# The hand-over of the segment maxima with exchanged matmul operands, in a graph network's attention stages

### Which function is being tuned?

```python
def gat_layer(x, src, dst, W, a_src, a_dst, bias, heads, out_ch):
    n = x.shape[0]
    xW = (x @ W).reshape(n, heads, out_ch)
    alpha_s = jnp.sum(xW * a_src, axis=-1)
    alpha_d = jnp.sum(xW * a_dst, axis=-1)
    e = jax.nn.leaky_relu(alpha_s[src] + alpha_d[dst], SLOPE)
    m = jax.ops.segment_max(e, dst, num_segments=n)
    w = jnp.exp(e - m[dst])
    z = jax.ops.segment_sum(w, dst, num_segments=n)
    alpha = w / z[dst]
    out = jax.ops.segment_sum(xW[src] * alpha[:, :, None], dst, num_segments=n)
    return out.reshape(n, heads * out_ch) + bias
h = jax.nn.elu(gat_layer(x, src, dst, W1, a_src1, a_dst1, b1, 4, 64))
return gat_layer(h, src, dst, W2, a_src2, a_dst2, b2, 1, 256)
```

### What does the change do?

The product that hands the maxima to the nodes exchanges its operands. Before, each of the 4 one-hot blocks (128 x 128) was the weights and its 16 (4 heads) or 4 (1 head) columns of ends streamed. Now the ends are the weights, laid out in blocks with zeros around them (64 or 16 columns), and the one-hot (128 columns) streams; the 4 products accumulate in one PSUM region of 64 or 16 rows (`hand_over`). ScalarE copies it to SBUF (`hand_out`), and one product with the identity turns it (`best_of`). The ends and the one-hots are made one step earlier, six one-hots are kept instead of four, `top_of` comes ahead of `gap_of` in VectorE's turn, and the unread products are gone.

```diff
--- before.py
+++ after.py
...
     by_act = GROUP // 2
+    EH, HOT = GROUP * 4 * H, 6
...
-        onehot = sb("onehot", [P, 4, GROUP * P])
+        onehot = sb("onehot", [P, HOT, GROUP * P])
...
-        ends = sb("ends", [P, 2, GROUP, 4, H])
+        ends = sb("ends", [P, 2, 5 * EH])
+        by_end = sb("by_end", [EH, 2, P])
         best, cand, over, grown, drop = (sb(x, [P, 2, H]) for x in ("best", "cand", "over", "grown", "drop"))
...
-        small_ps = [ph.psum(f"small_ps{u}", [P, 512]) for u in range(2)]
+        small_ps, handed_ps = ([ph.psum(f"{x}{u}", [P, 512]) for u in range(2)] for x in ("small_ps", "handed_ps"))
         best_ps, look_ps = ([small_ps[u][:, cols(x, 256)] for u in range(2)] for x in range(2))
-        spare_ps = ph.psum("spare_ps", [P, 512])
         sums_ps = [ph.psum(f"sums_ps{u}", [P, 512]) for u in range(4)]
...
@@ -2008,6 +2007,12 @@
                     act.wait_ge(looked, j - 1)
                 act.activation(hot_t[:, j % 2, :], dist[:, j % 2, :], ACT.Relu, bias=1.0, scale=-1.0).then_inc(hots, 1)
 
+            def hand_out(j):
+                act.wait_ge(handed, j + 1)
+                if j >= 2:
+                    act.wait_ge(maxed, j - 1)
+                act.copy(by_end[:, j % 2, :], handed_ps[j % 2][0:EH, 0:P]).then_inc(handed_out, 1)
+
             def factor_of(j):
                 act.wait_ge(drops, j + 1)
                 if j >= 4:
@@ -2030,13 +2035,15 @@
                 ins.then_inc(act_weighed, 1)
 
             act.wait_ge(cleared, 1)
-            for j in range(-4, STEPS):
+            for j in range(-5, STEPS):
+                if exists(j + 3):
+                    hand_out(j + 3)
                 if exists(j):
                     weigh(j)
                 if exists(j + 1):
                     factor_of(j + 1)
-                if exists(j + 4):
-                    terms_of(j + 4)
+                if exists(j + 5):
+                    terms_of(j + 5)
                 if exists(j + 3):
                     hot_t_of(j + 3)
                 if exists(j + 1):
@@ -2052,7 +2059,7 @@
                 if j >= 4:
                     pe.wait_ge(added, j - 3)
                 for k in range(GROUP):
-                    ins = pe.matmul(sums_ps[j % 4][:, 0:W], onehot[:, j % 4, cols(k, P)],
+                    ins = pe.matmul(sums_ps[j % 4][:, 0:W], onehot[:, j % HOT, cols(k, P)],
                                     weighed[:, j % 2, k, :, :].rearrange("p h c -> p (h c)"),
                                     start=(k == 0), stop=(k == GROUP - 1))
                 ins.then_inc(products, 1)
@@ -2068,32 +2075,33 @@
                                     start=True, stop=True)
                 ins.then_inc(looked, 1)
 
-            def best_of(j):
+            def hand_over(j):
+
                 pe.wait_ge(onehots, j + 1)
                 pe.wait_ge(ends_made, j + 1)
                 if j >= 2:
+                    pe.wait_ge(handed_out, j - 1)
+                for k in range(GROUP):
+                    ins = pe.matmul(handed_ps[j % 2][0:EH, 0:P], ends[:, j % 2, cols(k, EH)],
+                                    onehot[:, j % HOT, cols(k, P)], start=(k == 0), stop=(k == GROUP - 1))
+                ins.then_inc(handed, 1)
+
+            def best_of(j):
+                pe.wait_ge(handed_out, j + 1)
+                if j >= 2:
                     pe.wait_ge(bests, j - 1)
-                for k in range(GROUP):
-                    ins = pe.matmul(best_ps[j % 2][:, cols(k, 4 * H)], onehot[:, j % 4, cols(k, P)],
-                                    ends[:, j % 2, k, :, :].rearrange("p q h -> p (q h)"), start=True, stop=True)
-                ins.then_inc(maxed, 1)
-
-            def stream(n):
-
-                some = mem.iota[:, :].bitcast(BF16)
-                for _ in range(n):
-                    pe.matmul(spare_ps[:, :].rearrange("p (a n) -> p a n", a=2), some[:, 0:P],
-                              some.unsqueeze(1).broadcast_to([P, 2, 2 * P]), start=True, stop=True)
-
-            for j in range(-3, STEPS):
+                pe.matmul(best_ps[(j + 1) % 2][:, 0:EH], by_end[:, j % 2, :], mem.ident[0:EH, 0:EH], start=True, stop=True
+                          ).then_inc(maxed, 1)
+
+            for j in range(-4, STEPS):
                 if exists(j):
                     sum_of(j)
                 if exists(j + 2):
                     look_up(j + 2)
-                stream(STREAMED // 2)
                 if exists(j + 3):
                     best_of(j + 3)
-                stream(STREAMED // 2)
+                if exists(j + 4):
+                    hand_over(j + 4)
 
         @block.vector
         def _(dve):
@@ -2125,7 +2133,7 @@
                 u = j % 2
                 if part == 0:
                     dve.wait_ge(maxed, j + 1)
-                    dve.tensor_reduce(best[:, u, :], best_ps[u][:, 0:GROUP * 4 * H].rearrange("p (x h) -> p h x", h=H),
+                    dve.tensor_reduce(best[:, u, :], best_ps[1 - u][:, 0:EH].rearrange("p (x h) -> p h x", h=H),
                                       AX.X, ALU.max).then_inc(bests, 1)
                 dst = att.pair[:, bass.ds(whole.at(j)[0], 1), 0:H].rearrange("p t h -> p (t h)")
                 top = att.pair[:, bass.ds(whole.at(j)[0], 1), H:2 * H].rearrange("p t h -> p (t h)")
@@ -2167,8 +2175,9 @@
                 if part == 3:
                     dve.wait_ge(backs, j + 1)
                     if j >= 2:
-                        dve.wait_ge(maxed, j - 1)
-                    dve.tensor_tensor(ends[:, u, :, :, :],
+                        dve.wait_ge(handed, j - 1)
+                    dve.tensor_tensor(ends[:, u, :].rearrange("p (k c) -> p k c", k=GROUP)[:, :, 0:4 * H]
+                                      .rearrange("p k (q h) -> p k q h", h=H),
                                       back[:, u, 0:GROUP * H].rearrange("p (k h) -> p k h", h=H).unsqueeze(2)
                                       .broadcast_to([P, GROUP, 4, H]),
                                       marks.last[:, bass.ds(whole.at(j)[1], GROUP), :].unsqueeze(3)
@@ -2182,10 +2191,9 @@
 
             def onehot_of(j):
                 dve.wait_ge(rels, j + 1)
-                if j >= 4:
-                    dve.wait_ge(products, j - 3)
-                    dve.wait_ge(maxed, j - 3)
-                dve.tensor_tensor(onehot[:, j % 4, :].rearrange("p (k n) -> p k n", n=P),
+                if j >= HOT:
+                    dve.wait_ge(products, j - HOT + 1)
+                dve.tensor_tensor(onehot[:, j % HOT, :].rearrange("p (k n) -> p k n", n=P),
                                   mem.iota[:, :].unsqueeze(1).broadcast_to([P, GROUP, P]),
                                   rel[:, j % 4, :].unsqueeze(2).broadcast_to([P, GROUP, P]), ALU.is_equal
                                   ).then_inc(onehots, 1)
@@ -2217,20 +2225,22 @@
                     dve.tensor_tensor(into, into, sums_ps[j % 4][:, 0:W], ALU.add).then_inc(added, 1)
 
             dve.memset(terms[:, :, :], 0.0).then_inc(cleared, 1)
-            for j in range(-4, STEPS + 1):
+            dve.memset(ends[:, :, :], 0.0).then_inc(cleared, 1)
+            dve.wait_ge(cleared, 2)
+            for j in range(-5, STEPS + 1):
                 if exists(j):
                     weigh(j)
-                if exists(j + 4):
-                    rel_of(j + 4)
-                chains = [(gap_of, j + 1, 4), (top_of, j + 2, 6), (end_of, j + 3, 4)]
+                if exists(j + 5):
+                    rel_of(j + 5)
+                chains = [(top_of, j + 2, 6), (gap_of, j + 1, 4), (end_of, j + 4, 4)]
                 for part in range(6):
                     for of, n, parts in chains:
                         if exists(n) and part < parts:
                             of(n, part)
                     if part == 1 and exists(j - 1):
                         add(j - 1)
-                if exists(j + 3):
-                    onehot_of(j + 3)
+                if exists(j + 4):
+                    onehot_of(j + 4)
 
 
 def finish(nc, mem, e, att, x_kept, out):
```

More of the change, by code:

```diff
@@ L1684, in _ @@
             over_pairs(dve, step)
-STREAMED = 4
 class Attention:
@@ L1934, in attend @@
         key_loaded = [sem(f"key_loaded{r}") for r in range(DEEP)]
-        (cleared, arrived, freed, term_ins, dists, hots, rels, onehots, turns, scans, backs, ends_made, maxed,
+        (cleared, arrived, freed, term_ins, dists, hots, rels, onehots, turns, scans, backs, ends_made, handed, handed_out, maxed,
          bests, cands, overs, growns, drops, raised, looked, scores, lows, gaps, cuts, factors, weights,
@@ L1938, in attend @@
             sem(x) for x in ("cleared", "arrived", "freed", "term_ins", "dists", "hots", "rels", "onehots", "turns",
-                             "scans", "backs", "ends_made", "maxed", "bests", "cands", "overs", "growns", "drops",
+                             "scans", "backs", "ends_made", "handed", "handed_out", "maxed", "bests", "cands", "overs", "growns", "drops",
```

### What does the profiler show before the change?

One profiled execution on the slowest core, in us unless ns is written; L12 is line 12 of the kernel. 1 busy time (PEld: TensorE's weight loads), 2 busy tenths in 40 slices (PEclk: granted clock), 3 DMA queues, 4 the chain that ended last, 5 costly groups with the idle time before them and its releaser, 6 DMA issues. The chain is left out here.

```text
span 10538.5 us, 147001 instructions
## 1 busy us (share of the span) xinstructions
PE 7300.8 (69%) x30834; PEld 5184.6 (49%) x30834; DVE 5132.1 (49%) x19230; ACT 2933.3 (28%) x8312; POOL 6326.3 (60%) x6501
## 2 busy tenths in 40 slices
PE   0770356688566688677745667867888888699996
PEld 0330244443344443466634454334567777477774
DVE  8337122310245410244442345875367777667776
ACT  0220000012000012000023333444467777355553
POOL 4777777767777767777757774011066555076652
PEclk8885688898777888788977788987989999789998
DMA  1220233344455444444433332000144433154443
GB/s 46 100 99 1 63 103 101 101 136 144 148 162 168 143 133 145 133 124 123 127 97 103 100 102 80 14 9 7 43 140 130 119 110 102 43 153 137 128 119 101
DMA packets 640715, 1090.26 MB, mean 103 GB/s; under 512 B 241840, under 2 KB 321744, under 8 KB 638992
## 3 DMA queue, kind: packets, MB, share of 16 engines
q0 software_dynamic: 275968, 646.67, 22.0%
q1 hardware_dynamic: 364048, 435.89, 12.9%
HBM read 863.36 MB, written 218.68 MB: 103 GB/s over the span
## 5 line engine op out<-in xcount | busy, mean ns | idle before, releaser
L865 POOL DMA_INDIRECT rel_sum_rows<-rel_table,packed x2352 | 2352.2, 1000 | 753.8 <-issue 715.6
L908 PE MATMUL rel_sum_sums_ps<-rel_sum_rows,rel_sum_onehot 128*128 x5856 | 1790.8, 465 | 1419.1 <-ACTq L829 1229.4
L908 PEld LDWEIGHTS rel_sum_sums_ps<-rel_sum_rows,rel_sum_onehot 128*128 128x128 f32 x5856 | 1311.8, 233 | 1810.9 <-issue 1592.0
L607 PE MATMUL rel_product_ps<-rel_w,rel_turned 128*128 128x512 f32 (+1 forms) x3000 | 1272.9, 582 | 306.1 <-DVE rel_out L629 156.7
L1979 POOL DMA_INDIRECT x_nodes<-rows,packed x784 | 775.9, 990 | 645.3 <-POOLq L74 237.7
L1979 POOL DMA_INDIRECT x_nodes<-head_rows,packed x784 | 771.5, 984 | 638.1 <-SPq L1971 324.7
L955 DVE TENSOR_TENSOR acc<-acc,rel_sum_sums_ps 128x256 f32 (+1 forms) x732 | 308.1, 421 | 1686.0 <-PE rel_sum_sums_ps L908 1684.9
L607 PEld LDWEIGHTS rel_product_ps<-rel_w,rel_turned 128*128 128x128 f32 x3000 | 589.5, 201 | 951.6 <-issue 631.4
L2055 PE MATMUL attend_sums_ps<-attend_weighed,attend_onehot 128*128 128x260 f32 (+1 forms) x3904 | 1031.1, 411 | 30.2 <-issue 16.9
L668 POOL DMA_INDIRECT slots<-packed,dst_bucket x784 | 783.8, 1000 | 362.7 <-issue 249.3
L865 POOL DMA_INDIRECT mean_sum_rows<-table,packed x784 | 781.3, 996 | 329.5 <-issue 234.0
(11 more groups left out here) (335 smaller groups left out, 11360.4 us busy)
## 6 DMA issues: line engine op xcount, KB each, us to landing
rel_table<-rel_out SPq DMA_DIRECT2D x600, 256.0 KB
x_nodes<-key_rows SPq DMA_DIRECT2D x392, 256.0 KB
rel_sum_key_row<-key_rows SPq DMA_DIRECT2D x196, 256.0 KB
rel_sum_rows<-rel_table,packed POOLq DMA_INDIRECT x2352
rel_sum_erow<-edge_rows SPq DMA_DIRECT2D x196, 132.0 KB
rel_edge_rows<-in_attr SPq DMA_DIRECT2D x98, 256.0 KB
slots<-packed,dst_bucket POOLq DMA_INDIRECT x784, 2.1
edge_rows<-rel_edge_rows,src_bucket POOLq DMA_INDIRECT x784
```

What stands on the lines that cost most here:

```text
L607: ins = pe.matmul(self.product_ps[c][:, 0:n], self.turned[u][:, cols(k, P)], self.w[:, k, c * 512:c * 512 + n], start=(k == 0), stop=(k == 1))
L865: pool.indirect_dma_start(rows[:, n % (DEEP * GROUP), 0:D], None, table, bass.IndirectOffsetOnAxis(at.packed[:, n, 0:1], 0)).then_inc(land ...
L908: ins = pe.matmul(sums_ps[j % 4][:, 0:width], onehot[:, j % HOTS, cols(k, P)], rows[:, bass.ds(first + k, 1), :].rearrange("p a c -> p (a ...
```

### What were the times without the change?

| | |
|---|---|
| time, median of 3 executions | 10563.33 us (10555.22 to 10577.23) |
| profiled execution: time, span | 10540.21 us, 10538.5 us |
| mean granted TensorE clock over the span | 0.842 |
| busy in the span: PE, DVE, ACT, POOL | 69%, 49%, 28%, 60% |
| granted clock in 8200 to 8500 us (first `attend`), 9700 to 10000 us (second) | 0.95, 0.94 |
| `best_of` products, L2077, from 7900 us on | x3607 weight loads; VectorE's L2128, which reads them, idled 180.3 us for them over 207 steps of 4 heads and 215.7 us over 244 steps of one head |
| `stream` products, L2085, from 7900 us on | x1827, 389 ns each, 560.5 us busy |

### What was expected?

The attend stages would be bound by a new TensorE-ScalarE loop, 6.7 and 5.6 us a step, 490 us more; with half of the risks taken, 10563 + 540 = about 11100 us, range 10850 to 11380.

### Did it help?

The edit cost 13.6% of the run time.

| | before | after |
|---|---|---|
| median time | 10559.27 us (4 runs) | 11991.42 us (4 runs, 11975.62 to 12000.52) |
| span of the profiled execution | 10538.5 us | 11997.7 us |
| mean granted TensorE clock over the span | 0.842 | 0.75 |
| PE busy, in the whole span | 7300.8 us | 8128.8 us |
| DVE, ACT busy | 5132.1, 2933.3 us | 5156.1, 2968.1 us |

The ratio is 1.136, 95% interval [1.133, 1.139]: 1432 us slower. VectorE and ScalarE are busy for about as long as before (within 1.2%); TensorE is busy 828 us longer with fewer instructions (29834 instead of 30834).

The account below looks back on a forecast made before the run.

Parts of the forecast that it names:

- The loop: Attend stages: TensorE waits while ScalarE copies and weighs; steps of 6.7 and 5.6 us, 490 us more.
- TensorE's own turn: Attend step: sum 1.9 us, lookup 0.9 to 1.05, turning product about 0.25, hand-over about 0.95, about 4.1 us together.
- ScalarE's part: Attend step: copy about 0.3 us, weighing 2.02 or 0.91 us, about 0.3 us for hand-offs.
- the clock: First attend stage: if it falls to 0.85 or so, 4.1 us becomes 4.6 and 120 us more are lost.
- risks of 120 and 100 us: 120 us if the first stage's clock falls; 100 us if the 0.43 us before the lookup stays; half taken.
- The way to the other side: Attend stages: wait hides behind other work, 4.5 and 4.2 us a step, saving 390 us, 10175 us; chance of faster 0.07.

### Why was the prediction right in its way and wrong in its size?

**What caused the outcome.** The forecast was 11100 us, 540 more than before, in a range up to 11380. The changed kernel takes 11991 us, 1432 more than before (10559), because ScalarE's turn begins with the copy of the handed maxima, ahead of the weighing. TensorE makes those maxima last in its turn, and its next product needs the weighed rows, so the two engines take turns instead of overlapping. Moved behind the weighing, with everything else of the change kept, the same copy gives 10506.6 us, 0.4% faster than the kernel before (ratio 0.9964 [0.9950, 0.9978]). Of the 1432 us, the waiting at full clock is 391 us and the lower clock that comes with it 1041 us.

**The loop was read right.** The forecast said that TensorE would stand still in every step while ScalarE copies and weighs, and put a step at 6.7 and 5.6 us at full clock, 490 us more in all. With unread products filling just that wait, and a clock of 1.00, the steps took 6.5 and 5.3 us in the timeline (6.5 and 5.4 by the windows' counts) and the kernel 10938.6 us, which is 391 us more. TensorE's own turn came out at 1.83 + 0.88 + 0.36 + 1.02 = 4.09 us from start to start, where 4.1 had been said. Beside the weighing, ScalarE's part was mis-sized by about 0.2 us: copy and hand-offs together took 0.37 us, not 0.6.

**The step that failed is the clock.** The forecast put the second stage's clock at no cost and a fall to 0.85 in the first stage at a risk of 120 us, though it had a row with 59% busy at clock 0.74 in hand. It says that it takes half of its risks of 120 and 100 us, but its sum adds only 50 us for them, less a gain that it doesn't put into a number. The stages got 0.55 and 0.75. That is worth 1041 us, some twenty times what the sum allowed for: the same loop takes 11991.4 us as it is and 10938.6 us with the clock held up by unread products in the wait. Two things were missed:

- The clock was priced by TensorE's busy share, and this doesn't carry over. In these runs TensorE was busy 75% of the first stage with clock 0.55 (the changed kernel), 75% with clock 1.00 (the changed kernel with unread products put back) and 100% of the second stage with clock 0.50 (the old kernel with its unread products taken out). The last one by itself made the old kernel 6% slower, 11167.1 us. The unread products looked like pure cost in a table of busy times, 560 us, and were what held the old kernel's clock; the forecast counted their removal only as a gain.
- A lower clock lengthens the loop. TensorE's turn lies wholly on it, so at half clock its 4.1 us became 7.8, and with the 2.3 us of waiting the step became 10.1 us. The forecast let the clock cost 0.5 us a step in this stage.

The Trainium skill, page "TensorE: Matmul & The Clock Gate", section "Part 1: The HAM clock gate (the "warmup" mystery)", says that the throttled state is the default, that activity lifts it, and that in the kernels it measured only two ratios of this gate were seen, 1.2 and 2.4 GHz. The traces agree on the two levels; the windows of the changed kernel's second stage, half a microsecond each, show one after the other within a step (window, its length, busy us of PE, PEld, DVE, ACT and POOL, granted clock, DMA share, GB/s):

```profile
11001.50:11002.00 0.50, 0.00 (x0) 0.00 (x0) 0.50 (x6) 0.50 (x2) 0.00 (x0) 1.00 0.65 132
11002.00:11002.50 0.50, 0.00 (x0) 0.00 (x0) 0.42 (x5) 0.50 (x3) 0.00 (x0) 0.89 0.35 132
...
11003.00:11003.50 0.50, 0.50 (x2) 0.41 (x2) 0.23 (x1) 0.50 (x1) 0.50 (x1) 0.50 0.00 0
...
11005.00:11005.50 0.50, 0.50 (x3) 0.40 (x2) 0.34 (x2) 0.00 (x0) 0.30 (x1) 0.50 0.59 164
11005.50:11006.00 0.50, 0.50 (x3) 0.39 (x2) 0.00 (x0) 0.00 (x0) 0.39 (x1) 0.69 0.52 197
11006.00:11006.50 0.50, 0.50 (x7) 0.49 (x5) 0.00 (x0) 0.00 (x0) 0.50 (x1) 1.00 0.75 202
```

TensorE idles at 1.00, falls to 0.50 during the wait (the 0.89 is a window that holds both), runs most of the sum at 0.50 and the rest of the turn at 1.00. Every step from 11303 to 11392 us has the same 1.20 us idle and the same sum of 3.54 us, which fits the stage's mean of 0.75. The same section of the Trainium skill describes the gate by how busy the engine has been. If that is read as the busy time of a profile, this case disagrees: 300.00 us busy of 300, and clock 0.50.

**The way to the other side.** The forecast's case for a faster kernel was that the new wait hides behind other work: 4.5 and 4.2 us a step, 10175 us. It didn't happen for the kernel as changed. With the copy moved the loop is gone, and the kernel took 10506.6 us, with 5.2 and 5.0 us a step on average. Yet the typical step of that kernel is as short as this case had it. From one sum's start to the next the median is 4.45 us in the first stage and 4.02 us in the second; in the kernel before it is 5.13 and 4.60 us. The average is spoiled mainly by single long steps, as in these rows (start, duration, engine, line, operation; brackets give the idle time before):

```profile
8430.36 1.99 PE L2062 MATMUL attend_sums_ps<-attend_weighed,attend_onehot 128*128 128x260 f32 x8
8434.62 1.99 PE L2062 MATMUL attend_sums_ps<-attend_weighed,attend_onehot 128*128 128x260 f32 x8
...
8443.16 1.99 PE L2062 MATMUL attend_sums_ps<-attend_weighed,attend_onehot 128*128 128x260 f32 x8
8447.32 0.31 ACT L1992 ACTIVATE attend_terms<-x_nodes,att_less_least 128x16 f32 x1 [3.83 <-issue]
8451.36 3.81 PE L2062 MATMUL attend_sums_ps<-attend_weighed,attend_onehot 128*128 128x260 f32 x8 [2.78 <-issue]
...
9961.63 2.01 PE L2062 MATMUL attend_sums_ps<-attend_weighed,attend_onehot 128*128 128x257 f32 x8
9965.65 2.01 PE L2062 MATMUL attend_sums_ps<-attend_weighed,attend_onehot 128*128 128x257 f32 x8
```

About every eighth step ScalarE stands idle for 3.8 us ahead of `attend_terms`, the step takes 8.2 us (about 7.2 in the second stage), and the sum behind it runs at half speed. Of 177 steps of the first stage 24 took over 6.3 us; in the kernel before it was 9 of 168, and ScalarE pauses there too (for 2.9 us). The profile names no cause for the pause. In the program ScalarE fetches its step numbers from memory eight steps at a time, which fits the period; no run changes that. What the other parts of the change are worth one by one (the exchanged product, six one-hots, the order of VectorE's turn) no run separates.

**What stays open.** The wait alone, added to the old kernel with its unread products, gave clocks of 0.69 and 0.76 and 11625.4 us; the changed kernel with unread products in the old places and 1.72 us of idle time per step kept 1.00 and took 11178.9 us. Both idle nearly as long. They differ in the products (exchanged or not), a little in the unread columns, in ScalarE's copy and in the order of VectorE's turn, and no run separates these. So what lowers the clock in this kernel is known by what cures it (the wait removed, or filled), and no general rule for the clock follows from these kernels.

### What carries over to other kernels?

When a value goes TensorE to ScalarE and back in a software pipeline, look at where its link stands in each engine's fixed order. A copy of the newest value placed ahead of work on an older step makes that work wait for the whole turn of the other engine, here 391 us for a copy of 0.26 us, and moving one call cured it. Before taking out products that nobody reads, or letting TensorE wait once in each step, price the step at the lower clock too, with TensorE's turn doubled. A high busy share in the profile is no assurance. And look at the spread of the steps beside their average: here the median step had the expected length, and about one long step in eight spoiled the average.

### What did the runs show of the hardware that was not expected?

- TensorE busy without a gap (300.00 of 300 us, from 10000 to 10300 us) can be granted 0.50 throughout: the old kernel's second stage without its four unread 128x512 bf16 products (0.50 to 0.53 in the stage's other windows from 9700 us on). With them it was 0.94, so that adding 4 products a turn made each step faster, 4.9 instead of 300 / (1057/24) = 6.8 us.
- The kernel with the small operand as weights and the 128-column one-hot streaming had a clock of 0.91 and 0.89 without any unread product, once the copy was moved; that these products are the reason is likely and not shown. Taken from start to start in the timelines of the first stage at full clock, these cost 1.02 us a step and the turning product 0.36 us, for 0.81 us of the products they replace.
- An idle time of 1.2 us in a step of 6.8 us went with a half-clock stretch in every step of the second stage, while 1.72 us in a step of 7.0 us went with a full clock in another kernel.
